# Softmax maxima by bf16 matmuls, unpaced scatters, shared experts in fp32 with the running sum in PSUM

## The edit

- The maxima are kept in fp32 (`ms`), split into a bf16 term and the rest, transposed, and written to `mt` as bf16; `sel` is bf16, so the subtracting matmul has two bf16 operands.
- The wait ahead of each scatter is gone.
- The shared experts' weights stay unsplit in fp32 (`wsh`), loaded at the start ahead of the second group's inputs; their tokens (`xf`) and hidden values (`act`) are not split either, and every product is one fp32 matmul. The copy out of PSUM of the transposed tokens is ScalarE's, and VectorE has no part of the shared up-projection.
- The sum runs in the PSUM bank of the shared down-projection; only the last of the four multiply-adds writes SBUF, to `ob`, which now is the buffer `yo`. The bank is free for TensorE only then.
- Only the 16 routed experts are staged and split.

```diff
--- before.py
+++ after.py
@@ -121,7 +121,8 @@
         gw = sb("gw", [P, B, TOPK])
 
         flat = sb("flat", [1, 4 * P], I32)
-        wall = sb("wall", [P, NX, 2, 2, E], F32R)
+        wall = sb("wall", [P, NRT, 2, 2, E], F32R)
+        wsh = sb("wsh", [P, NSH, 2, E])
 
         early = ExitStack()
 
@@ -133,7 +134,7 @@
         mask = sa("mask", [P, 2])
         neg_half = sa("neg_half", [P, GT])
         sel32 = sa("sel32", [P, 4, P])
-        sel = sa("sel", [P, 4, P], F32R)
+        sel = sa("sel", [P, 4, P], BF16)
         lower = sa("lower", [P, P])
         lowb, oneb = sa("lowb", [P, P], BF16), sa("oneb", [P, P], BF16)
         base = sa("base", [P, NRT])
@@ -145,9 +146,9 @@
         qt = [sa(f"qt{k}", [P, KC, T]) for k in range(2)]
         vp = [sa(f"vp{k}", [P, GT, NH, HW]) for k in range(2)]
         pr = sa("pr", [P, NH, P])
-        mx = sa("mx", [P, NH])
-        ms = [sa(f"ms{k}", [P, 4, 32], F32R) for k in range(2)]
-        mt = [sa(f"mt{k}", [P, P], F32R) for k in range(2)]
+        mb = sa("mb", [P, NH], BF16)
+        ms = [sa(f"ms{k}", [P, 4, 32]) for k in range(2)]
+        mt = [sa(f"mt{k}", [P, P], BF16) for k in range(2)]
         osb = sa("osb", [P, 4, P])
         rd = sa("rd", [P, NH])
         o = sa("o", [P, NH, HD])
@@ -187,13 +188,14 @@
         wt = [sc(f"wt{k}", [P, 2, 2, E], F32R) for k in range(3)]
         xh = [sc(f"xh{k}", [P, KC, T], F32R) for k in range(2)]
         xl = [sc(f"xl{k}", [P, KC, T], F32R) for k in range(2)]
+        xf = [sc(f"xf{k}", [P, KC, T]) for k in range(2)]
         act = sc("act", [P, 4, T])
         hh = sc("hh", [P, 4, T], F32R)
         hl = sc("hl", [P, 4, T], F32R)
         yo = [sc(f"yo{k}", [P, GT, E]) for k in range(2)]
         gb = [sc(f"gb{k}", [P, GT, TOPK, E]) for k in range(2)]
         yr = [sc(f"yr{k}", [P, GT, E]) for k in range(2)]
-        ob = [sc(f"ob{k}", [P, GT, E]) for k in range(2)]
+        ob = yo
         late.close()
 
         banks = [es.enter_context(nc.psum_tensor(f"A{b}", [P, 512], F32)) for b in range(8)]
...
@@ -281,18 +277,19 @@
                 sp.dma_start(token_rows(x2d, g), x2[g % 4][:, :, :]).then_inc(x2_kept[g % 4], 16)
 
             def WS(g):
-                if g + 2 < NX:
+                if g + 2 < NRT:
                     sp.wait_ge(stage_done, g + 1)
                     load_weights(g + 2)
 
             def load_weights(r):
-                sp.dma_start(stage[r % 2][:, :, :, :], wall_in[:, r:r + 1, :, :]).then_inc(stage_in[r % 2], 16)
+                sp.dma_start(stage[r % 2][:, :, :, :], wall_in[:, NSH + r:NSH + r + 1, :, :]).then_inc(stage_in[r % 2], 16)
 
             load_x(0)
             load_ctx(0)
             for dst, src in ((wks, wk), (wqs, wq), (wvs, wv), (wos, wo)):
                 sp.dma_start(dst[:, :, :], src.rearrange("(c p) n -> p c n", p=P)).then_inc(w_in, 16)
             sp.dma_start(wr[:, :, :], rw.rearrange("(c p) r -> p c r", p=P)).then_inc(w_in, 16)
+            sp.dma_start(wsh[:, :, :, :], wall_in[:, 0:NSH, :, :]).then_inc(w_in, 16)
             load_x(1)
             load_ctx(1)
             load_weights(0)
@@ -337,7 +334,9 @@
                     load_unit(t + 3)
 
             def SUM(g):
-                sp.wait_ge(add_done, TOPK * GT * (g + 1))
+                sp.wait_ge(add_done, 16 * (g + 1))
+                for b in FFN_BANKS["DN"](NT + g):
+                    wait_drained(sp, b, "DN", NT + g)
                 sp.dma_start(token_rows(out, g), ob[g % 2][:, :, :]).then_inc(stored[g % 2], 16)
                 if g + 2 < G:
                     load_y(g + 2)
...
@@ -503,7 +502,7 @@
 
             pe.wait_ge(const_pool, 3)
             pe.wait_ge(const_set, 1)
-            pe.wait_ge(w_in, 80)
+            pe.wait_ge(w_in, 96)
             run(ATT, {"K0": K0, "K1": K1, "Q0": Q0, "Q1": Q1, "VA": VA, "VB": VB, "XT": XT, "S": Sc, "MT": MT, "ST": ST,
                       "PV": PV, "OTR": OTR, "OT": OT, "OP": OP, "XT2": XT2, "RL": RL, "RK": RK})
 
@@ -519,32 +518,39 @@
             def U(r):
                 t = r if r < NT else NT + (r - NT) // NSH
                 b = 2 + r % 2
-                if r < NT:
-                    pe.wait_ge(wc, t + 1)
-                    w = wt[t % 3][:, :, :, :]
-                else:
-                    w = wall[:, (r - NT) % NSH, :, :, :]
                 for c in range(KC):
                     wait_drained(pe, c, "TR", t)
                 wait_free(pe, b, "U", r)
-                passes = [(w[:, 0, kw, c * P:(c + 1) * P], m[t % 2][:, c, :])
-                          for c in range(KC) for kw, m in ((0, xh), (0, xl), (1, xh))]
+                if r < NT:
+                    pe.wait_ge(wc, t + 1)
+                    w = wt[t % 3]
+                    passes = [(w[:, 0, kw, c * P:(c + 1) * P], m[t % 2][:, c, :])
+                              for c in range(KC) for kw, m in ((0, xh), (0, xl), (1, xh))]
+                else:
+                    w = wsh[:, (r - NT) % NSH, 0, :]
+                    passes = [(w[:, c * P:(c + 1) * P], xf[t % 2][:, c, :]) for c in range(KC)]
                 for k, (wgt, m) in enumerate(passes):
                     ins = mm(banks[b][:, :], wgt, m, start=k == 0, stop=k == len(passes) - 1)
                 ins.then_inc(fill[b], 1)
 
             def DN(t):
                 ups = [t] if t < NT else [NT + NSH * (t - NT) + k for k in range(NSH)]
-                wait_low(pe, ups[-1])
+                if t < NT:
+                    pe.wait_ge(h_lo, t + 1)
+                else:
+                    for r in ups:
+                        wait_drained(pe, 2 + r % 2, "U", r)
                 own = FFN_BANKS["DN"](t)
                 for b in own:
                     wait_free(pe, b, "DN", t)
                 for q in range(GT):
                     dst = banks[own[q // 2]][:, (q % 2) * E:(q % 2 + 1) * E]
-                    passes = []
-                    for k, r in enumerate(ups):
-                        w = wt[t % 3][:, 1, :, :] if t < NT else wall[:, k, 1, :, :]
-                        passes += [(h[:, r % 4, q * P:(q + 1) * P], w[:, kw, :]) for h, kw in ((hh, 0), (hl, 0), (hh, 1))]
+                    tok = slice(q * P, (q + 1) * P)
+                    if t < NT:
+                        w = wt[t % 3][:, 1, :, :]
+                        passes = [(h[:, t % 4, tok], w[:, kw, :]) for h, kw in ((hh, 0), (hl, 0), (hh, 1))]
+                    else:
+                        passes = [(act[:, r % 4, tok], wsh[:, k, 1, :]) for k, r in enumerate(ups)]
                     for k, (h, w) in enumerate(passes):
                         ins = mm(dst, h, w, start=k == 0, stop=k == len(passes) - 1)
                     if q % 2 == 1:
@@ -612,12 +618,15 @@
             def TR(t):
                 for c in range(KC):
                     wait_filled(act_e, c, "TR", t)
-                    ac(xh[t % 2][:, c, :], banks[c][:, :], ACT.Copy).then_inc(x_hi, 1)
+                    if t < NT:
+                        ac(xh[t % 2][:, c, :], banks[c][:, :], ACT.Copy).then_inc(x_hi, 1)
+                    else:
+                        ac(xf[t % 2][:, c, :], banks[c][:, :], ACT.Copy).then_inc(drain[c], 1)
 
             def U(r):
                 wait_filled(act_e, 2 + r % 2, "U", r)
                 if r >= 4:
-                    wait_low(act_e, r - 4)
+                    act_e.wait_ge(h_lo, min(r - 3, NT))
                 ac(act[:, r % 4, :], banks[2 + r % 2][:, :], ACT.Gelu).then_inc(drain[2 + r % 2], 1)
 
             def DN(t):
...
@@ -679,14 +688,15 @@
             def Sc(n):
                 for b in range(4):
                     wait_filled(dve, b, "S", n)
-                    v.reduce_max(mx[:, 4 * b:4 * b + 4], banks[b][:, :].rearrange("p (h t) -> p h t", h=4), AX.X)\
+                    v.reduce_max(ms[n % 2][:, b, 0:4], banks[b][:, :].rearrange("p (h t) -> p h t", h=4), AX.X)\
                         .then_inc(drain[b], 1)
                 for b in range(4):
                     wait_drained(dve, b, "S", n)
-                m4 = mx[:, :].rearrange("p (b r) -> p b r", b=4)
-                v.tensor_copy(ms[n % 2][:, :, 0:4], m4).then_inc(m_hi, 1)
+                m4 = ms[n % 2][:, :, 0:4]
+                bf = mb[:, :].rearrange("p (b r) -> p b r", b=4)
+                v.tensor_copy(bf, m4).then_inc(m_hi, 1)
                 dve.wait_ge(m_hi, n + 1)
-                v.tensor_tensor(ms[n % 2][:, :, 4:8], m4, ms[n % 2][:, :, 0:4].bitcast(F32), ALU.subtract).then_inc(m_lo, 1)
+                v.tensor_tensor(ms[n % 2][:, :, 4:8], m4, bf, ALU.subtract).then_inc(m_lo, 1)
 
             def OTR(n):
                 wait_filled(dve, 7, "OTR", n)
@@ -774,7 +784,7 @@
                 wait_drained(dve, 1, "RK", g)
 
             def WS(g):
-                if g < NX:
+                if g < NRT:
                     s = stage[g % 2][:, :, :, :]
                     dve.wait_ge(stage_in[g % 2], 16 * (g // 2 + 1))
                     hi, lo = wall[:, g:g + 1, :, 0, :], wall[:, g:g + 1, :, 1, :]
...
```

(65 more changed lines are left out.)

## The computation

```python
def reference(x, ctx, Wq, Wk, Wv, Wo, shared_up, shared_down, routed_up, routed_down, router_w):
    # x, ctx: (128, 128, 256) fp32; 16 heads of 16; 2 shared and 16 routed experts, width 128, top 4
    def attention(q, k, v):
        qh, kh, vh = heads(q @ Wq.T), heads(k @ Wk.T), heads(v @ Wv.T)
        scores = jnp.einsum('bhse,bhte->bhst', qh, kh) / jnp.sqrt(16.0)
        attn = jax.nn.softmax(scores, axis=-1)
        return jnp.einsum('bhst,bhtd->bshd', attn, vh).reshape(B, S, E) @ Wo.T

    def ffn(x):
        xt = x.reshape(-1, 256)
        shared = jnp.einsum('tse,she->th', gelu(jnp.einsum('th,seh->tse', xt, shared_up)), shared_down)
        probs = jax.nn.softmax(xt @ router_w.T, axis=-1)
        topk_p, topk_i = jax.lax.top_k(probs, 4)
        gate = jnp.zeros_like(probs).at[jnp.arange(xt.shape[0])[:, None], topk_i].add(topk_p)
        act = gelu(jnp.einsum('th,reh->tre', xt, routed_up)) * gate[:, :, None]
        return (shared + jnp.einsum('tre,rhe->th', act, routed_down)).reshape(x.shape)

    x = x + attention(layernorm(x), ctx, ctx)
    return x + ffn(layernorm(x))
```

## The kernel as it stood

| stretch of the span, us | PE busy | PEld busy | DVE busy | ACT busy | POOL busy | PE clock | DMA share |
|---|---|---|---|---|---|---|---|
| 400 to 1750 (attention) | 1100.23 | 766.38 | 691.50 | 445.59 | 725.59 | 0.89 | 0.25 |
| 1850 to 2150 (routed experts) | 293.86 | 264.35 | 244.99 | 173.11 | 191.87 | 1.00 | 0.77 |
| 2600 to 2900 (shared experts and sums) | 106.18 | 96.35 | 136.71 | 29.28 | 237.13 | 0.64 | 0.48 |
| whole span | 2242.5 | 1726.1 | 1683.0 | 975.0 | 1871.3 | 0.845 | |

### Profiler output for the unedited kernel

The page is one execution under the profiler, slowest core; times in us unless marked ns, Lnnn a source line. Parts: engine busy times, 40 slices in busy tenths (PEclk is TensorE's granted clock), DMA queues, the critical chain, the costliest instruction groups (busy, mean ns, idle before and its releaser), DMA issues.

```text
span 3121.9 us, 55896 instructions
## 1 busy us (share of the span) xinstructions
PE 2242.5 (72%) x21056; PEld 1726.1 (55%) x21056; DVE 1683.0 (54%) x4681; ACT 975.0 (31%) x1826; POOL 1871.3 (60%) x1716
## 2 busy tenths in 40 slices
PE   6888888888888888888886399999993333343331
PEld 3665656565656555655564388888883233333221
DVE  3555555555555455555544388788864444444443
ACT  2433333333333333333332255555550010000100
POOL 3355555555555555555545566666657778787776
PEclk8988888998988899999996699999996666666665
DMA  4223232323222222222212477777774444554443
GB/s 169 66 72 101 72 102 72 101 70 96 77 90 74 82 82 89 78 94 74 96 57 73 143 275 277 276 277 273 278 265 149 149 145 146 155 155 148 147 127 116
DMA packets 207370, 420.50 MB, mean 135 GB/s; under 512 B 25601, under 2 KB 124929, under 8 KB 207106
## 3 DMA queue, kind: packets, MB, share of 16 engines
q1 hardware_dynamic: 157954, 282.65, 27.0%
q0 software_dynamic: 49152, 134.28, 13.2%
HBM read 215.50 MB, written 201.33 MB: 134 GB/s over the span
## 4 chain that ended last, share of the span: by engine, by line
PE 39%; POOL 20%; DVE 17%; issue 9%; another core or an unknown queue 9%; ACT 6%; DMA 1%; DVEq 0%; POOLq 0%; SPq 0%; ACTq 0%
POOL gb L1004 20%; PE A L382 5%; PE A L355 4%; PE A L433 4%; PE A L450 4%; PE A L549 3%; PE A L533 3%; ACT pr L593 3%; PE A L472 3%; PE A L437 3%; DVE mx L682 3%; DVE xl L866 3%; PE A L516 2%; PE A L465 2%
## 5 line engine op out<-in xcount | busy, mean ns | idle before, releaser
L967 POOL DMA_INDIRECT xs<-xn,idx x512 | 502.0, 980 | 713.2 <-PE A L450 317.3
L1004 POOL DMA_INDIRECT gb<-ys,idx x512 | 615.6, 1202 | 174.2 <-issue 174.2
L516 PE MATMUL A<-ident,xr 128*128 128x128 f32 x1408 | 209.3, 298 | 496.4 <-DVE xl L866 444.6
L516 PEld LDWEIGHTS A<-ident,xr 128*128 128x128 f32 x1408 | 179.9, 154 | 536.3 <-issue 467.1
L900 DVE SCALAR_TENSOR_TENSOR ob<-gb,gw,ob 128x256 f32<-128x256 f32 x512 | 205.5, 478 | 444.5 <-DMA gb<-ys,idx 444.5
L593 ACT ACTIVATE pr<-A 128x512 f32<-128x512 f32 x512 | 264.5, 604 | 564.1 <-remote 292.4
L682 DVE TENSOR_REDUCE mx<-A 128x4 f32<-128x512 f32 x512 | 316.8, 681 | 185.5 <-remote 124.4
L621 ACT ACTIVATE act<-A 128x512 f32<-128x512 f32 x208 | 124.6, 599 | 633.4 <-remote 379.0
L615 ACT ACTIVATE xh<-A 128x512 fp32r<-128x512 f32 x352 | 194.2, 600 | 287.0 <-PE A L516 194.3
L989 POOL TENSOR_TENSOR hl<-act,hh 128x512 fp32r<-128x512 f32 x144 | 186.9, 1298 | 146.8 <-DVE hh L871 146.8
L413 PE MATMUL A<-km,qt 32*128 32x256 f32 x2048 | 238.6, 429 | 22.9 <-issue 19.9
(11 more groups left out here) (158 smaller groups left out, 4625.3 us busy)
## 6 DMA issues: line engine op xcount, KB each, us to landing
xr<-xs SPq DMA_DIRECT2D x144, 512.0 KB
ys<-yo SPq DMA_DIRECT2D x144, 512.0 KB, 3.8
xb<-in_x SPq DMA_DIRECT2D x32, 512.0 KB
cg<-in_ctx_t SPq DMA_DIRECT2D x32, 512.0 KB
yd<-xb SPq DMA_DIRECT2D x32, 512.0 KB, 3.1
x2d<-xn SPq DMA_DIRECT2D x32, 512.0 KB, 3.3
xr<-x2d SPq DMA_DIRECT2D x32, 512.0 KB
yr<-yd SPq DMA_DIRECT2D x32, 512.0 KB
```

Source lines behind the costliest of these rows:

```text
L516: ins = tr(banks[c][:, q * P:(q + 1) * P], xr[t % 3][:, q, c * P:(c + 1) * P], ident[:, :])
L967: q.indirect_dma_start(xs, bass.IndirectOffsetOnAxis(ap=idx[:, n, k:k + 1], axis=0), x2[g % 4][:, i, :], None).then_inc(sent[g % 4], 16)
L1004: q.indirect_dma_start(gb[p][:, i, k, :], None, ys, bass.IndirectOffsetOnAxis(ap=idx[:, n, k:k + 1], axis=0)).then_inc(got[p], 16)
```

## Measured

Run time went up by 2.2%.

The changed kernel takes 3192.45 us (median of 9 runs, 3179.15 to 3207.54), the kernel before 3124.59 us beside it: a ratio of 1.0219 (1.0199 to 1.024), slower by 2.2%, where 2970 us had been forecast. The profiled execution took 3188.12 us, with a span of 3186.4 us and a mean granted clock of 0.834.

What follows compares the result with a forecast made beforehand. The prediction took GpSimd's issue of 512 gathers to bound the last stage, TensorE to set the pace in attention and bound the routed stage. 3123 - 145 - 15 + 2 = 2965 us, stated as 2970 us, range 2935 to 3010.

Steps and rivals of the forecast that it cites:

- The scatters without pacing: Attention: scatters that are not paced only shift GpSimd work that nothing waits for: 0, give or take 10 us.
- The gathers: Last stage: without the long gather, 512 gathers at 1.26 us each, about 145 us saved, all on the path.
- The maxima: Attention: bf16 maxima take 0.05 to 0.3 us off a sequence of about 13.4 us, some 15 us over 128 sequences.
- The case for a slower kernel: Long gather stays; bunched scatters hold up VectorE and attention's layer norms, 0.3 us a sequence: about 3150 us; chance slower 0.03.
- The long gather of 5.18 us in each group: Last stage: read as held off GpSimd's port by VectorE's 16 multiply-adds with two SBUF inputs; expected to vanish.
- TensorE's work for a group: Last stage: shared experts' matmuls need some 9 us, up to 18 us at half clock, fitting under 20.2 us of gathers.
- Plain fp32 for the shared experts: Last stage: TensorE gets dearer, two fp32 products of 256 columns taking 1.13 us at full clock.
- The earlier weight load: Ahead of the start: one more weight load costs about 2 us.
- the routed stage: Routed experts: bound by TensorE, the stage stays as it was.

## Looking back

### Why the prediction was wrong

The main cause of the slowdown is that the scatters lost their pacing. With the pacing alone put back the changed kernel took 3117.55 us, 0.37% less than the kernel before; with the pacing alone taken out, the kernel before took 3201.65 us, 2.3% more. The time is lost on TensorE: when GpSimd issues its scatters one after the other, every 1.26 us, the results of matmuls that were already taken up come up to 6 us late, and attention takes 75 us more.

The forecast of 2970 us failed by 222 us, and two of its terms account for most of that. The scatters without pacing, put at 0, cost 75 us and made the kernel slower. The gathers, which were to bring 145 us, brought 10.5 us, so 134.5 us are missing there; with the pacing put back the kernel was still far above 2970 us for that reason. The maxima, put at 15 us, brought nothing.

- **The scatters without pacing were put at 0, give or take 10 us. This step turned the gain into a loss, by 75 us.** It followed from "nothing waits for the scatters", which is true. But it asked only who waits for GpSimd, and not what GpSimd's DMAs do to TensorE. The trace of before had a hint: while no scatters were under way, the first four sequences took 39 to 40 us; with router and scatters four took about 52 us on average. With the same bytes copied by SyncE's queue attention ended 338 us earlier than with unpaced scatters, so pacing, which gives back 75 us, seems to leave most of the cost in place. How spreading the scatters gives back these 75 us is open: with pacing the results of TensorE come late too, by 1 to 5 us. The case for a slower kernel named bunched scatters, but at 0.3 us a sequence and on VectorE; it was 0.6 us (75.1 / 128), on TensorE.
- **The long gather of 5.18 us in each group was to vanish. It did:** the longest of 512 gathers takes 1017 ns. By the Trainium skill ("SBUF — State Buffer", section "Who interferes with whom") a VectorE instruction with two SBUF inputs contends with a GpSimd instruction that reads SBUF; the traces agree on both sides, as the long gather is gone with the sum in PSUM (1017 ns at most) and returns with the sum in SBUF (4056 ns at most). The 5.18 us were not the same in each group: there were 31 long gathers, of 3.59 to 5.18 us, and they began well after the multiply-adds had begun, behind gathers of 1.1 to 1.3 us.
- **This was to save 145 us, all on the path. This is the step that failed by most: it saved 10.5 us between the first and the last gather.** 16 gathers without a break do take 20.2 us in most groups. But once the stream has run on through a few groups, TensorE starts one instruction every 2.1 to 2.8 us: one down-projection of sixteen matmuls took 36.4 us where others take 6.3 us. The sum waits for it, the buffers for the sum, and GpSimd for the buffers, for 98.8 + 16.0 = 114.8 us in all. A pause of 2.5 us after each group of 16 gathers cuts the stage to 725.3 us, from 756.3 us without it on the same chip (768.9 us on the chip of the main result). The long gather had been a cost and also a break: where it is there, in the kernel before and with the sum put back into SBUF, no matmul of the last stage has idle time of 1.3 to 3 us before it that nothing explains. With the sum in PSUM alone, the kernel before got slower by 0.58% (3146.72 us).
- **TensorE's work for a group was put at 9 to 18 us, under the 20.2 us of the gathers.** Where the gathers have a break, it is less than 20.2 us: with the pause, a down-projection of 6.36 us and an up-projection of 3.60 us follow each other, 10 us at a mean granted clock of 0.74. The step took for granted that matmuls run at the rate that they have elsewhere.
- **Plain fp32 for the shared experts was counted only as dearer matmuls.** With fp32 and the sum in SBUF the stage takes 740.2 us, 39.2 us less than before, and the gathers' own time falls by 38.8 us (from 615.6 us to 576.8 us). Most long gathers take 3.26 us in place of 5.18 us, and VectorE has no casts and splits behind the multiply-adds. That these are the reason fits the rows, and was not tried apart.
- **The bf16 maxima were to bring 15 us. They brought nothing:** with pacing, the last scatter starts at 1750.6 us with bf16 and at 1750.2 us with fp32r.
- **The earlier weight load** moves the first exponential from 50.3 us to 50.9 us (2 us were forecast), **and the routed stage** stays, 546.1 us and 546.8 us, as forecast.

Seen together: +75.1 us in attention, +0.7 us in the routed stage, -10.5 us in the last.

### What to carry to other kernels

A wait ahead of a DMA that GpSimd issues can be worth more than it costs, even where nothing waits for the DMA: look at what TensorE does while such DMAs come back to back, and compare a stretch with them to one without. Before counting an engine's stall as pure gain, ask what ran freely during it; when it is removed, put a short pause in its place and measure both. And when an engine waits for a matmul, compare its start with the matmul's row: a gap of microseconds can mean that TensorE was held up where its own rows look busy or idle for no reason.

### What the runs showed of the hardware

- Indirect DMAs that GpSimd issues back to back hold up TensorE. 512 scatters of 128 KB, not paced, cost attention 338 us, 0.66 us each, against copies of the same size from the same buffers by SyncE's queue, and TensorE's granted clock was 0.86 in place of 0.97, while its work came with gaps. The copies went to contiguous rows; whether the issuing or the scattered rows cost the time was not tried apart. The Trainium skill ("SBUF — State Buffer", section "Who interferes with whom") has it that DMA never contends with a compute engine. With SyncE's queue, at 101 GB/s, the trace agrees: results were picked up 0.25 to 0.35 us after the matmul was taken up. With GpSimd's scatters they came up to 6 us late all the same, and there the measurement decides. By which path was not found: fp32, fp32r and transposes of 128 to 512 columns all came at 2.1 to 2.8 us an instruction, which speaks against the array itself, but no run isolates that. From 2624 to 2662 us, in one such stall, the profile's instruction queue moved a single packet (0.02 MB); whether the fetching of instructions has a part in it was not tried.
- In the last stage the effect depends on breaks. At 22.5 us a group, with a pause of about 2.5 us in it, 7 matmuls had idle time of 1.3 to 3 us before them; without pauses 57 had (48 on the chip of the run with the pause). In the changed kernel two or three groups in a row took 20.2 to 22.1 us each, and then one took 30 to 38 us (in two places with one of 24.7 or 26.9 us between).
- A multiply-add on VectorE costs the same with its second input and its output in PSUM: 484 ns, and 478 ns with all in SBUF.
